# A software-pipelined vision tower: the list of steps in another order, the next image's load at another place in it

## What was changed

The same steps stand in another order. `load` stands after `e1 5` in place of after `w2 2 3`, and in the list of SyncE that is after `e2 4` in place of between `e2 2` and `e2 3`; `regroup 7`, which it waits for, is later too. Some steps also pass the border of a slot: `apply2 1` goes from the second place to the end of the slot before, `norm2 1` to the next slot's opening, `z 0` and `norm0 1` to the next slot, `w1 0 0` to the slot before, `ft 1` to the next slot. `fx 0` and `fx 1` stand near the end of the slot. Nothing else is changed.

```diff
 SLOT_ORDER = """
-  C z3t 1, M w1 0 0, B z 1, B+ apply2 1, A conv 0, B zt 1, M w1 0 1, M norm3 0, C z3t 2, A conv 1, M low 0,
-  M w1 0 2, B+ split2 1, A regroup 0, M w1 0 3, A regroup 1, A conv 2, A conv 3, M w1 1 0, C z3t 3, B logits 0,
-  M w2 0 0, A filters 0 0, A filters 1 0, M ft 2, M w1 1 1, M w2 0 1, M low 1, A filters 0 1, C z3t 0,
-  A filters 1 1, A norm0 0, M w1 1 2, B scale 1, B logits 1, M w1 1 3, A filters 0 2, M w2 0 2, M w2 0 3,
-  A filters 1 2, M ft 3, B zt 2, B fx 0, C wi 0, A filters 0 3, M low 2, A regroup 2, A filters 1 3, A regroup 3,
-  B logits 2, M low 3, A prepare 0, M w1 2 0, A patches 0, A regroup 4, B zt 3, A regroup 5, M w1 2 1, A patches 1,
-  M w2 1 0, B norm2 0, M norm3 1, B logits 3, A patches 2, M w2 1 1, M stats3 0, M w1 2 2, A involve 0, C wi 1,
-  B fx 1, A patches 3, M low 4, B kmax, M w1 2 3, M w2 1 2, C e1 0, M w1 3 0, B qmax, B kshift, M w2 1 3, C e1 1,
-  A regroup 6, A involve 1, M w2 2 0, M low 5, A patches 4, M stats3 1, M w1 3 1, M w2 2 1, A prepare 1, B norm2 1,
-  B- z 0, C e2 0, A patches 5, A patches 6, A stats0 0, B pool, M w1 3 2, C wi 2, A stats0 1, M w1 3 3, B qsum,
-  A prepare 2, B mix, A norm0 1, A regroup 7, C wi 3, B mixt, C e2 1, M low 6, M w2 2 2, B qt 0, B experts, C e1 2,
-  M low 7, B attend 0, M apply3 0, C e1 3, C e2 2, B stats2 0, M w2 2 3, A load, B attend 1, A involve 2, M w2 3 0,
-  B qt 1, M w2 3 1, B stats2 1, M w2 3 2, M w2 3 3, C wi 4, A stats0 2, C wi 5, B attend 2, M stats3 2, M stats3 3,
-  B- scale 0, M split3 0, C e1 4, C e2 3, C e2 4, A patches 7, C e1 5, C wi 6, B stats2 2, B attend 3, C wi 7,
-  C e2 5, C e1 6, B stats2 3, C e1 7, A involve 3, C e2 6, B apply2 0, C e2 7, C out 0, A stats0 3, A prepare 3,
-  B split2 0, C out 1, M apply3 1, C out 2, M- ft 0, M split3 1, M- ft 1, B- zt 0, C out 3
+  C z3t 1, M w1 0 1, A conv 0, M w1 0 2, M ft 1, B+ split2 1, B+ norm2 1, M low 0, A conv 1, M w1 0 3, C z3t 2,
+  A conv 2, M low 1, M w1 1 0, M w1 1 1, C z3t 3, B logits 0, A conv 3, M w2 0 0, M w2 0 1, C z3t 0, M low 2,
+  M w1 1 2, M w1 1 3, M w2 0 2, B zt 1, A regroup 0, M ft 2, C wi 0, A filters 0 0, C wi 1, A filters 1 0,
+  A prepare 0, M ft 3, M w2 0 3, B scale 1, M w1 2 0, A+ norm0 1, B z 0, B logits 1, C e1 0, A filters 0 1,
+  M w2 1 0, A filters 1 1, B zt 2, A filters 0 2, C wi 2, A filters 1 2, B zt 3, M w1 2 1, B z 1, A regroup 1,
+  M w2 1 1, M low 3, M stats3 0, A filters 0 3, A filters 1 3, M low 4, B logits 2, M w2 1 2, M w1 2 2,
+  A regroup 2, M w2 1 3, A regroup 3, B logits 3, A regroup 4, A patches 0, A patches 1, C e2 0, A patches 2,
+  A patches 3, M w1 2 3, A involve 0, M norm3 0, B kmax, A regroup 5, C e1 1, C wi 3, B qmax, A involve 1,
+  B kshift, M w1 3 0, M w1 3 1, A norm0 0, A prepare 1, C e2 1, M w2 2 0, M stats3 1, C e1 2, A stats0 0,
+  A patches 4, B pool, M w2 2 1, M w1 3 2, M w1 3 3, M low 5, C e1 3, A patches 5, C e2 2, A stats0 1, B qsum,
+  B mix, C wi 4, A regroup 6, M low 6, B mixt, A patches 6, C wi 5, M w2 2 2, B norm2 0, B qt 0, M low 7,
+  M apply3 0, B experts, M w2 2 3, B attend 0, B stats2 0, M w2 3 0, M w2 3 1, B attend 1, C e1 4, A prepare 2,
+  C e2 3, B qt 1, B stats2 1, M w2 3 2, M stats3 2, M w2 3 3, M stats3 3, M split3 0, C e2 4, A regroup 7, B fx 0,
+  C e1 5, A load, A involve 2, C wi 6, A stats0 2, C wi 7, B attend 2, C e2 5, C e1 6, A prepare 3, B- scale 0,
+  B stats2 2, B attend 3, C e1 7, B stats2 3, C e2 6, A patches 7, C e2 7, A involve 3, M norm3 1, B apply2 0,
+  C out 0, A stats0 3, B split2 0, M apply3 1, C out 1, C out 2, M- ft 0, M split3 1, C out 3, B apply2 1, B fx 1,
+  B- zt 0, M- w1 0 0
 """
```

## What the kernel has to compute

```python
h = tok(x)                               # A: 1x1 conv, relu, a 3x3 filter for every pixel, applied to x
h = h + attn(layernorm(h))               # B: attention with 4 pooled keys a head, softmax over q and over k,
                                         # M: then layernorm, m = gelu(h2 @ W1 + b1) @ W2 + b2
h = h + ffn(layernorm(h))                # C: relu(x @ Wi.T + bi), two layers in which each of 64
                                         #    segments uses the expert that route_id names, then Wo
```

## Where the time went without the edit

| | before |
|---|---|
| median of 3 runs | 801.46 us |
| the profiled execution's own time | 801.76 us |
| its span | 799.9 us |
| TensorE matmul busy | 675.9 us (85%) |
| VectorE busy | 615.6 us (77%) |
| ScalarE busy | 533.4 us (67%) |
| GpSimd busy | 446.0 us (56%) |

### One profiled run, no edit

How to read it: one execution, slowest core, us unless ns; L and a number is a source line. 1 busy time by engine, 2 the same in 40 slices (tenths; PEclk the granted TensorE clock), 3 DMA queues, 4 the chain that set the end, 5 groups by cost and what they waited for, 6 DMA issues and landing times.

```text
span 799.9 us, 16905 instructions
## 1 busy us (share of the span) xinstructions
PE 675.9 (85%) x6201; PEld 469.0 (59%) x6201; DVE 615.6 (77%) x1495; ACT 533.4 (67%) x912; POOL 446.0 (56%) x650
## 2 busy tenths in 40 slices
PE   2869674887499989998999899989999979988887
PEld 0556552666376667764776477657766655464434
DVE  6776887897899859985998689885998788685221
ACT  0224313584669867986788687876798778889853
POOL 0075449638963976198708971697439952732200
PEclk9779777997699999999999999999999999999999
DMA  6242046004000331004300430052000200030132
GB/s 85 63 55 58 1 87 74 1 2 76 0 2 9 59 63 35 2 21 69 73 2 15 75 74 2 8 82 53 21 9 25 57 20 14 22 74 14 38 75 66
DMA packets 60982, 31.68 MB, mean 40 GB/s; under 512 B 42660, under 2 KB 55780, under 8 KB 60900
## 3 DMA queue, kind: packets, MB, share of 16 engines
q1 hardware_dynamic: 59424, 30.59, 20.5%
q10 hardware_dynamic: 1476, 0.01, 0.1%
HBM read 20.09 MB, written 10.50 MB: 38 GB/s over the span
## 4 chain that ended last, share of the span: by engine, by line
DVE 37%; PE 32%; ACT 11%; POOL 8%; issue 6%; DMA 3%; SPq 3%; ACTq 0%; DVEq 0%; POOLq 0%
PE psum L1202 6%; DVE ge_lo L939 5%; DVE bn L824 5%; PE psum L1190 5%; PE psum L1195 4%; ACT normed L597 4%; DVE wide L818 3%; DMA ew<-expert_w 3%; POOL st L491 2%; DVE kmx L840 2%; DVE kmx L873 2%; PE psum L1047 2%; DVE qrow L866 2%; DVE y L801 2%; DVE xrun L814 2%
## 5 line engine op out<-in xcount | busy, mean ns | idle before, releaser
L491 POOL TENSOR_TENSOR st<-st,neg_half 128x16 f32<-128x16 f32 x48 | 143.0, 2979 | 3.8
L481 POOL TENSOR_TENSOR st<-bn 128x16 f32<-128x16 f32 x48 | 19.5, 407 | 194.7 <-DVE bn L824 194.1
L610 ACT ACTIVATE gelu<-psum,b_col 128x512 f32<-128x512 f32 x128 | 87.2, 684 | 39.6 <-PE psum L1163 39.0
L939 DVE TENSOR_TENSOR ge_lo<-gelu,ge_hi 128x1024 f16<-128x1024 f32 x64 | 87.9, 1385 | 5.9 <-ACT ge_hi L615 5.5
L959 DVE TENSOR_TENSOR h<-psum,h 128x512 f32<-128x512 f32 x32 | 22.1, 689 | 88.8 <-PE psum L1202 88.6
L597 ACT ACTIVATE normed<-h,st 128x64 f32<-128x64 f32 x256 | 86.4, 428 | 0.0
L1190 PE MATMUL psum<-hid_a,ew 128*128 128x512 f32 x128 | 71.6, 656 | 11.4 <-DMA ew<-expert_w 10.0
L615 ACT ACTIVATE ge_hi<-gelu 128x1024 f16<-128x1024 f32 x64 | 67.6, 1057 | 5.9
L1195 PE MATMUL psum<-hid_b,ew 128*128 128x512 f32 x128 | 69.2, 637 | 0.7 <-ACT hid_a L619 0.5
L824 DVE BATCH_NORM_STATS2 bn<-h 128x6 f32<-128x64 f32 x512 | 69.3, 209 | 0.0
L1202 PEld LDWEIGHTS psum<-fo_w,hid_c 128*128 128x128 f32 x512 | 61.7, 192 | 0.9
(11 more groups left out here) (208 smaller groups left out, 1879.9 us busy)
## 6 DMA issues: line engine op xcount, KB each, us to landing
ew<-expert_w SPq DMA_DIRECT2D x64, 129.0 KB, 2.1
out<-h SPq DMA_DIRECT2D x64, 128.0 KB, 2.4
xpad<-in_x SPq DMA_DIRECT2D x8, 288.0 KB, 5.8
xpad<-in_x SPq DMA_DIRECT2D x8, 272.0 KB, 4.5
xpad<-in_x SPq DMA_DIRECT2D x8, 256.0 KB, 6.8
expert_w<-sp SPq DMA_DIRECT2D x2, 1024.0 KB, 11.7
xpad<-in_x SPq DMA_DIRECT2D x8, 240.0 KB, 6.8
z3T<-in_constants SPq DMA_DIRECT2D x1, 134.0 KB
```

Source lines behind the costliest of these rows:

```text
L491: link(pool.tensor_tensor(s[:, 7, :], s[:, 6, :], neg_half[:, 0:HT], ALU.pow))
L610: act.activation(gelu[:, u % 2, f, :], psum[:, b, :], ACT.Gelu, bias=b1_col[:, f:f + 1]).then_inc(freed[b], 1)
L939: dve.tensor_tensor(ge_lo[:, u % 3, :, :], gelu[:, u % 2, :, :], ge_hi[:, u % 3, :, :], ALU.subtract).then_inc(ge_low, 1)
```

## Measured

Run time went down by 3.5%.

The changed kernel takes 771.49 us, the median of 4 runs (770.07 to 772.22), beside 798.71 us of the kernel before on the same chip; the ratio is 0.9647, 95% interval 0.9613 to 0.9681, so 3.5% faster. The profiled execution took 772.22 us, with a span of 770.4 us against 799.9 before.

What follows compares the result with a forecast made beforehand. The prediction took TensorE as the bound in the steady slots and VectorE as the second. Its sum was 801.5 - 10 (waits for ew) - 6 (VectorE's opening) = 786 us, 8 in 10 between 772 and 803.

Steps and rivals of the forecast that it cites:

- 10 us from the transfers: In the steady slots, issuing x after the last expert fetch removes TensorE's 5 waits for ew: about 10 us.
- no order can win much in the middle: Steady slots: TensorE, the bound, is busy 37.07, 37.77 and 36.04 of 40 us, leaving little slack.
- VectorE's crowded opening: Slot's opening: moving apply2 1 out saves 0.5 to 1 us a slot, about 6 us over the run.
- The filling and draining slots are unchanged: Slots at the run's start and end: taken as unchanged.
- The way to the other side: Late apply2 1 holds VectorE for GpSimd: 2 us in eight slots, about 808 us; slower by over 1%: 0.12.

Runs made afterwards that it cites:

- e2: In the kept text a compute step of the list (`e2 4`), not a run; the run e2_load_back put the load back in the changed kernel: 772.09 us.

## Afterwards

### Why the prediction was right in direction and too small

It said faster, 786 us with 772 to 803 as the range, by two terms: 10 us from the transfers and 6 us from VectorE. The time was 771.49 us, a gain of 27 us where 16 were summed; the kernel before, at 798.71 us over four runs, accounts for 2.8 us of the distance to 786, since the sum started from 801.5.

**The main cause.** The new order of the compute steps is what made the kernel faster; the load's new place was not needed. With the load put back among the expert fetches and the rest of the new order kept, the kernel took 772.09 us against 771.49. With the load moved alone in the old order it took 792.61 against 798.95. What the traces show of how: from a full slot of the kernel before to one of the changed kernel, TensorE's idle time fell from 84.84 - 79.68 = 5.2 us to 78.45 - 76.30 = 2.2, and its busy time, for the same work, from 79.7 to 76.3, because it no longer ran some microseconds at half clock. Half of that busy time lay behind a wait that went, the one for ew (the expert weights). The other half lay behind a wait that stayed, as shown below, so fewer waits are not the whole account.

**TensorE is busy 36 to 37.8 of 40 us, so no order can win much in the middle.** This is the step that failed, and it made the sum too small. Five slots in the middle gave 23.5 us. The busy figure held time at half clock: the rows it was read from show 0.96 granted, and the prediction did not price that. Of the idle time it counted only the waits for ew and a guess for VectorE. Windows of the kernel before, two around the wait ahead of the k mixing, two around the wait for ew, then two of 1 us from inside the low stretches (length, then the busy time of PE, PEld, DVE, ACT and POOL, and the granted clock third from the end):

```profile
426.82:430.82 4.00, 2.88 (x25) 1.77 (x26) 3.07 (x6) 2.96 (x5) 3.61 (x9) 0.97 0.14 35
430.82:434.82 4.00, 4.00 (x22) 2.22 (x21) 3.03 (x6) 1.55 (x3) 3.92 (x2) 0.61 0.00 0
450.82:454.82 4.00, 2.04 (x5) 0.69 (x4) 3.93 (x12) 1.46 (x3) 3.69 (x5) 0.95 0.61 106
454.82:458.82 4.00, 4.00 (x36) 2.28 (x35) 0.13 (x1) 1.68 (x3) 3.76 (x10) 0.62 0.00 0
431.00:432.00 1.00, 1.00 (x4) 0.74 (x3) 0.15 (x1) 0.36 (x1) 1.00 (x1) 0.50 0.00 0
455.00:456.00 1.00, 1.00 (x2) 0.00 (x0) 0.00 (x0) 0.21 (x1) 1.00 (x2) 0.50 0.00 0
```

In both places TensorE is idle for 1 to 2 us, and the next 4 us are busy throughout at about 0.6: they cover some of each of the two levels, 1.2 GHz (0.50 granted, as in the last two rows) and 2.4 GHz. At 0.61 and 0.62 these 8 us do the work of 4.9 at the full clock, so the two cost 3.1 us, nearly all of the 3.4 us of busy time that a slot gained. The same instructions of `involve 3` show it in the kernel before, first behind the wait for ew, then in the slot that loads no x:

```profile
456.04 1.97 PE L1072 MATMUL psum<-wide,xpatch 108*64 108x64 f32 x32
...
622.90 1.15 PE L1072 MATMUL psum<-wide,xpatch 108*64 108x64 f32 x32
```

The Trainium skill, TensorE: Matmul & The Clock Gate, Part 1: The HAM clock gate, describes these two states, 1.2 GHz after idling and 2.4 GHz under load; the trace agrees, 0.50 granted in the two rows of 1 us and 0.57 over 4 us behind a wait of 3 us in the run with apply2 1 placed later.

The wait ahead of the k mixing, though, is still there in the new order. Its rows in TensorE's timeline, the kernel before first, then the changed kernel (in brackets the idle time ahead of the row and what ended it):

```profile
429.54 1.09 PE L1115 MATMUL psum<-khT,head_w 128*64 128x4 f32 x16 [1.12 <-DVE khT L881]
```

```profile
495.54 1.09 PE L1116 MATMUL psum<-khT,head_w 128*64 128x4 f32 x16 [0.96 <-DVE khT L882]
```

In the kernel before, half clock follows it in three neighbouring full slots, and not in the next one, the slot that loads no x, where the wait is 1.12 us too. In the changed kernel, where it is 0.94 to 0.96 us, half clock follows it in one of three slots. Waits of 0.87 and 0.60 us in the same slots of the kernel before are followed by none. What decided whether the clock fell behind this one wait was not found.

**The load behind the last expert fetch takes away 10 us of waiting for ew, the expert weights.** The wait did go. Its cause was x's bytes: with each of the four parts of x cut to two rows, and all four issues left ahead of the ew, the old order took 791.75 us, as with the load moved (792.61), and the ew landed in 2.0 us. The old order was open to it because its fetch followed x at once (4.39 us to land, against a median of 2.1); in the new order it follows 4.3 us later, and with the load in the old place no wait for ew remains. So the 10 us were 3 to 4 more than the load's move is worth in the old order (6 to 7 us), and beside the new order it is worth nothing that the runs show (771.49 and 772.09 us). The Trainium skill, DMA: Bandwidth & Descriptors, Queues, rings and completion order, says that each DMA engine consumes the descriptors of one ring in order; the late landing behind x agrees with that.

**VectorE's crowded opening pays 6 us, because apply2 1 moves out of it.** It moved in the list and hardly in time, and the 6 us were a guess that no run bears out: VectorE starts the step 7.7 us after the slot's first store before (386.49 - 378.82) and 7.8 after (370.04 - 362.23). The step does matter the other way: placed directly ahead of split2 1, it starts at 11.1 us (471.55 - 460.44), ScalarE and then TensorE wait for it, and the kernel took 797.32 us.

**The filling and draining slots are unchanged.** True of the filling (the third image's maximum over k starts at 242.08 and 241.01 us), not of the drain, which gave 4.9 us; why was not looked into.

**The way to the other side,** that the late apply2 1 holds VectorE for GpSimd, did not come: in the changed kernel it follows the last output add without a gap. Its sum does not come out either: 2 us in each of eight slots are 16 us, which take 786 back to 802 and not to 808.

**What stays open.** Which steps of the new order carry the gain was not found. The order also gives ten steps another PSUM bank (`patches 3`, `involve 0`, `ft 1`, `ft 2` and six of the `w1` steps), and every run kept the banks of the kernel it started from, so the banks' part is untested. In the old order the load behind the last fetch, `conv 2` and `conv 3` ahead of `split2 1`, and `involve 3` behind `e2 7` together gave 787.85 us, 11 to 12 of the 27. Moving two expert steps ahead of a 5.4 us block of ScalarE as well gave 8 back (795.9), and putting expert steps behind that block in the new order cost 67 (838.67). So the places hang together, and these moves, taken from one order into the other, did not add up to the difference between the two.

### What to carry to other kernels

A high busy share of TensorE is not a floor: read the granted clock beside it, and look behind each short wait for microseconds at half clock (two such stretches cost 3.4 us of a slot of 84.84 here). Where engines walk one list in order, look for the step that stands directly ahead of another engine's part that needs it; a few places more between them were worth 25.8 us here. Before a gain is put down to one part of a change, run the change without that part.

### What the runs showed that was not expected

One step placed 3.3 us later in a slot (11.1 for 7.8) cost 25.8 us over the run (797.32 - 771.49). The half clock behind a wait of about the same length does not come every time: of three neighbouring slots of the changed kernel one has it (busy 77.73 us, clock 0.98) and two have not (76.30, 1.00), with the same order and the same work, which alone makes slots of 79.74 and 78.43 us. A load of 1 MB could be moved across two small fetches for 6 us in one order and for nothing in the other.
